# Mamba-2 scan on eight cores: partial sums of y, the masked product and the normalised input kept in PSUM, D x made by channel on GpSimd and turned by TensorE

### Which function is being tuned?

```python
def _mamba2(x, ...):                 # d_inner 512, state 64, 8 heads of 64
    zxbcdt = einsum('bld,ed->ble', x, in_proj_w)
    z, xBC, dt_raw = split(zxbcdt)
    dt = softplus(dt_raw + dt_bias)
    xBC = silu(causal_conv4(xBC) + conv_b)
    xs, Bm, Cm = split(xBC)          # xs: 8 heads x 64
    dA, dtx = exp(dt * -exp(A_log)), dt[..., None] * xs
    def step(h, inp):
        h = dA_t * h + dtx_t * B_t
        return h, einsum('bhpn,bn->bhp', h, C_t)
    y = scan(step) + D_param[None, None, :, None] * xs     # the skip term D x
    y = y * silu(z)
    y = y * rsqrt(mean(y * y) + EPS) * norm_w
    return einsum('ble,de->bld', y, out_proj_w)
def _mlp(x, ...):
    return gelu(x @ fc_w.T + fc_b) @ proj_w.T + proj_b

x = x + 0.5 * ffn_fp4(layernorm(x))
u = layernorm(x)
v = u + _mamba2(layernorm(u) * ln1_w + ln1_b)
x = x + v + _mlp(layernorm(v) * ln2_w + ln2_b)
x = x + 0.5 * ffn_fp4(layernorm(x))
```

### Which lines change?

The skip term is now made before the turn: GpSimd multiplies xs_own, which has channels on partitions, by a factor per channel (d_col, built once by two small ScalarE copies), one chunk ahead. TensorE turns the four pieces into yi, and the mixing's matmuls add to them. The ScalarE copy and the VectorE addition of skip are gone. The sum of y's parts is written to PSUM bank 0 (y_part), the state's update goes to bank 1 (hu) and no longer waits for the reading of yx, the masked product g_mask lies in bank sc, and the MLP's affine result is written over its input in PSUM (banks 6 and 5 for the first pair of tiles) in place of the SBUF tile d_xT. Cut to its core, with the existing helper turn() first:

```diff
         def turn(pe, bank, pieces):
             for n, src in enumerate(pieces):
                 m = pe.matmul(bank[:, n * P:(n + 1) * P], src, ident[:, :], is_transpose=True, start=(n == 0),
                               stop=False, skip_group_check=True)
             return m
...
         taps, cbias = sb("taps", [P, CT, TAPS]), sb("cbias", [P, CT])
-        carry, d_row = sb("carry", [P, 1]), sb("d_row", [P, NH])
+        carry, d_row, d_col = sb("carry", [P, 1]), sb("d_row", [P, NH]), sb("d_col", [P, DT])
         dtb, alog, a_root, a_inf = (sb(n, [P, NH]) for n in ("dtb", "alog", "a_root", "a_inf"))
-        skip = sb("skip", [P, NH, HD])
+        skip = sb("skip", [P, DT, P])
         after, upto, ones = sb("after", [P, P]), sb("upto", [P, P]), sb("ones", [P, P])
...
             H, Hd = mid("H", [NS, NH, HD]), mid("Hd", [NS, NH, HD])
-            g_mask = mid("g_mask", [P, P])
             pre_bt = mid("pre_bt", [P, GROUP, NS])
...
             d_xn, xo = mid("d_xn", [P, PAIR, D]), mid("xo", [P, PAIR, D])
-            d_xT = mid("d_xT", [P, KD, PT])
             d_xT_hi, d_xT_lo = mid("d_xT_hi", [P, KD, PT], F32R), mid("d_xT_lo", [P, KD, PT], F32R)
...
         ip, tr, sc, yx, seg, yi = banks[0:3], banks[2], banks[3], banks[4], banks[5:7], banks[7]
+        y_part, hu = banks[0], banks[1][0:NS, :]
+        g_mask = sc[:, 2 * P:3 * P]
         z_banks = yi, seg[1], yi, ip[1]
...
-        d_tr, d_fc, d_pj = (banks[0:2], banks[3:5]), ((banks[0], banks[5]), (banks[3], banks[5])), (banks[1], banks[4])
+        d_tr, d_fc, d_pj = ((banks[6], banks[5]), banks[3:5]), ((banks[6], banks[5]), (banks[3], banks[5])), (banks[1], banks[4])
...
         z_ready, z_used = sem("z_r"), sem("z_used")
-        skip_x_ready, skip_ready = sem("skip_x"), sem("skip_r")
+        skip_ready, skip_turned, d_col_ready = sem("skip_r"), sem("skip_turned"), sem("d_col_r")
         yT_ready, yhi_ready, ylo_ready, out_ready, x3_ready = (sem(n) for n in ("yT_r", "yhi", "ylo", "out_r", "x3"))
...
+        def skip_factors_act(act):
+            for half in range(2):
+                which = slice(half * HD, (half + 1) * HD)
+                act.activation(d_col[which, :], d_row[which, :].rearrange("p (c two) -> p two c", two=2)[:, half, :], ACT.Copy)\
+                   .then_inc(d_col_ready, 1)
+
         def exponent_act(act):
+            skip_factors_act(act)
             act.wait_ge(const_ready, 2)
...
             pe.wait_ge(bt_ready, ch)
+            pe.wait_ge(mix_ready, ch * 2)
             bT = xs_own[0:NS, CT - 1, tile(ch)]
...
-            act.wait_ge(dtx_ready, ch + 1)
-            act.wait_ge(yg_ready, ch)
-            act.activation(skip[:, :, :], heads(tr), ACT.Copy).then_inc(skip_x_ready, 1)
-
         def front_dve(dve, ch):
...
         def front_pool(pool, ch):
...
                 spread_a_pool(pool, ch + 1)
-            if ch == 0:
-                pool.wait_ge(const_in, 16 * N_CONST)
-            pool.wait_ge(skip_x_ready, ch + 1)
-            pool.tensor_tensor(skip[:, :, :], skip[:, :, :], spread(d_row[:, :], HD), ALU.mult).then_inc(skip_ready, 1)
             if ch + 1 < GROUP:
...
                 pool.tensor_tensor(Hd[:, :, :], H[:, :, :], spread(edec[0:NS, NH:2 * NH], HD), ALU.mult).then_inc(hd_ready, 1)
+                skip_pool(pool, ch + 1)
+
+        def skip_pool(pool, ch):
+            if ch == 0:
+                pool.wait_ge(xs_ready, OWN * CT + CT)
+                pool.wait_ge(d_col_ready, 2)
+            else:
+                pool.wait_ge(skip_turned, ch)
+            pool.tensor_tensor(skip[:, :, :], xs_own[:, 0:DT, tile(ch)], spread(d_col[:, :], P), ALU.mult).then_inc(skip_ready, 1)
...
         def chunk_pe(pe, ch):
...
             pe.wait_ge(z_used, GROUP)
+            pe.wait_ge(skip_ready, ch + 1)
+            turn(pe, yi, [skip[:, ct, :] for ct in range(DT)]).then_inc(skip_turned, 1)
             pe.wait_ge(dtx_ready, ch + 1)
...
                     pe.wait_ge(mix_ready, ch * 2 + (hd // HALF + 1))
-                m = pe.matmul(yi[:, hd * HD:(hd + 1) * HD], mix[:, hd, :], dtx[:, hd, :], start=(hd == 0),
+                m = pe.matmul(yi[:, hd * HD:(hd + 1) * HD], mix[:, hd, :], dtx[:, hd, :], start=False,
                               stop=(hd == NH - 1), skip_group_check=True)
...
                 pe.wait_ge(bt_ready, ch + 1)
-                pe.wait_ge(yx_used, ch + 1)
-                pe.matmul(yx[0:NS, :], bt[:, 0:NS], dtx_end[:, :, :].rearrange("p h e -> p (h e)"), start=True, stop=True)\
+                pe.matmul(hu, bt[:, 0:NS], dtx_end[:, :, :].rearrange("p h e -> p (h e)"), start=True, stop=True)\
                   .then_inc(hu_ready, 1)
...
         def chunk_dve(dve, ch):
-            yc = Chain(dve, y_chain, ch, 2)
+            yc = Chain(dve, y_chain, ch, 1)
             dve.wait_ge(edec_ready, ch + 1)
...
             dve.wait_ge(yx_used, ch + 1)
-            dve.wait_ge(skip_ready, ch + 1)
-            yc.done(dve.tensor_tensor(heads(y), heads(y), skip[:, :, :], ALU.add))
             dve.wait_ge(yi_ready, ch + 1)
-            yc.done(dve.tensor_tensor(y, yi, y, ALU.add))
+            yc.done(dve.tensor_tensor(y_part, yi, y, ALU.add))
             yc.close()
...
             dve.wait_ge(yT_ready, ch)
-            dve.tensor_tensor(yg, y, sz[:, ch, :], ALU.mult).then_inc(yg_ready, 1)
+            dve.tensor_tensor(yg, y_part, sz[:, ch, :], ALU.mult).then_inc(yg_ready, 1)
             if ch + 1 < GROUP:
...
                 dve.wait_ge(hu_ready, ch + 1)
-                dve.tensor_tensor(H[:, :, :], heads(yx[0:NS, :]), Hd[:, :, :], ALU.add).then_inc(h_ready, 1)
+                dve.tensor_tensor(H[:, :, :], heads(hu), Hd[:, :, :], ALU.add).then_inc(h_ready, 1)
...
         def y_norm_pe(pe, ch):
             pe.wait_ge(yg_ready, ch + 1)
-            pe.wait_ge(skip_x_ready, ch + 1)
+            pe.wait_ge(dtx_ready, ch + 1)
             for k in range(DT):
...
-                pe.wait_ge(conv_ready, 2 * CT)
-                pe.wait_ge(z_used, GROUP)
+                pe.wait_ge(decay_ready, GROUP * 2)
             for kt in range(KD):
...
                 dve.wait_ge(d_xt_ready, h * KD + kt + 1)
-                dve.tensor_scalar(d_xT[:, kt, :], d_tr[h][kt][:, 0:PT], ln2_wc[:, kt:kt + 1], ln2_bc[:, kt:kt + 1],
+                dve.tensor_scalar(d_tr[h][kt][:, 0:PT], d_tr[h][kt][:, 0:PT], ln2_wc[:, kt:kt + 1], ln2_bc[:, kt:kt + 1],
                                   ALU.mult, ALU.add).then_inc(d_xa_ready, 1)
...
         def mlp_split_act(act, h):
...
                 act.wait_ge(d_xa_ready, h * KD + kt + 1)
-                act.activation(d_xT_hi[:, kt, :], d_xT[:, kt, :], ACT.Copy).then_inc(d_xhi_ready, 1)
+                act.activation(d_xT_hi[:, kt, :], d_tr[h][kt][:, 0:PT], ACT.Copy).then_inc(d_xhi_ready, 1)
...
         def mlp_split_dve(dve, h):
...
                 dve.wait_ge(d_xhi_ready, h * KD + kt + 1)
-                dve.tensor_tensor(d_xT_lo[:, kt, :], d_xT[:, kt, :], d_xT_hi[:, kt, :].bitcast(F32), ALU.subtract)\
+                dve.tensor_tensor(d_xT_lo[:, kt, :], d_tr[h][kt][:, 0:PT], d_xT_hi[:, kt, :].bitcast(F32), ALU.subtract)\
                    .then_inc(d_xlo_ready, 1)
...
                     pe.wait_ge(low_ready_pool, len(BY_POOL))
-                    pe.wait_ge(decay_ready, GROUP * 2)
             q = h * KFF + n
...
                  ("conv", OWN, 4), ("silu", OWN, 2), ("pre_state", 2), ("pre_state", 3),
-                 ("silu", OWN, 3), ("silu", OWN, 4), ("sums", 0, 0), ("sums", 0, 1),
+                 ("silu", OWN, 3), ("silu", OWN, 4), ("sums", 0, 0), ("sums", 0, 1), ("skip",),
                  ("front", 0), ("once", 1), ("once", 2)]
...
         def chunk(ch):
...
                             spread_a_pool(pool, 0)
+                        elif what == "skip":
+                            skip_pool(pool, 0)
                         elif what == "front":
```

### What does the profiler show before the change?

One profiled execution on the slowest core, in us unless ns is written; L12 is line 12 of the kernel. 1 busy time (PEld: TensorE's weight loads), 2 busy tenths in 40 slices (PEclk: granted clock), 3 DMA queues, 4 the chain that ended last, 5 costly groups with the idle time before them and its releaser, 6 DMA issues.

```text
span 271.2 us, 3630 instructions; the slowest of 8 cores (266.6 to 271.2 us)
## 1 busy us (share of the span) xinstructions
PE 217.9 (80%) x1170; PEld 170.8 (63%) x1170; DVE 202.3 (75%) x423; ACT 146.8 (54%) x312; POOL 145.0 (53%) x205
## 2 busy tenths in 40 slices
PE   0046769699999996996979989999877968968685
PEld 0024557488789895783756346566777967745684
DVE  4799999968979699569788384788954578775571
ACT  2145454547778677689486643314454563614532
POOL 2376767724876859827774453774320154162530
PEclk9999875959999999899999977999799999979999
DMA  6998100000000000000000000000000000000001
GB/s 157 284 342 253 25 0 0 5 0 0 2 0 0 1 2 0 0 1 2 0 0 19 0 2 1 1 2 0 0 2 1 0 2 0 1 0 0 2 19 58
DMA packets 8050, 8.07 MB, mean 30 GB/s; under 512 B 2592, under 2 KB 7200, under 8 KB 8032
## 3 DMA queue, kind: packets, MB, share of 16 engines
q1 hardware_dynamic: 7216, 7.06, 8.9%
q10 hardware_dynamic: 816, 0.79, 1.0%
HBM read 7.19 MB, written 0.52 MB: 28 GB/s over the span
## 4 chain that ended last, share of the span: by engine, by line
PE 32%; DVE 30%; ACT 14%; POOL 12%; issue 9%; DMA 2%; ACTq 1%; SPq 0%; DVEq 0%; POOLq 0%
PE gu L300 6%; PE gu L302 5%; PE gu L301 5%; POOL hq L545 2%; DVE h_room L577 2%; POOL hq L548 2%; DVE h_room L644 2%; DMA w<-in_L_ffn_w_gate 2%; DVE w L403 2%; PE hT_ps L307 2%; DVE gu L317 2%; ACT d_h L1629 2%; DVE gu L619 2%; POOL own_room L1363 1%; ACT h_room L661 1%
## 5 line engine op out<-in xcount | busy, mean ns | idle before, releaser
L300 PE MATMUL gu<-gu_hi,f_xT_hi 128*128 128x512 f32 (+1 forms) x72 | 31.8, 442 | 3.7 <-DVE h_room L644 2.6
L301 PE MATMUL gu<-gu_lo,f_xT_hi 128*128 128x512 f32 (+1 forms) x72 | 30.1, 418 | 0.0
L302 PE MATMUL gu<-gu_hi,f_xT_lo 128*128 128x512 f32 (+1 forms) x72 | 30.0, 417 | 0.0
L545 POOL TENSOR_TENSOR hq<-h_magic,h_room 128x704 f32<-128x704 bf16 (+1 forms) x12 | 18.6, 1547 | 18.3 <-DVE h_room L644 18.3
L531 POOL TENSOR_TENSOR xq<-x_magic,f_xn 128x256 f32<-128x256 bf16 x12 | 8.3, 693 | 25.0 <-DVE f_xn L636 25.0
L300 PE MATMUL xd<-dn_hi,hT_hi 128*128 128x256 f32 x60 | 18.9, 316 | 1.4 <-ACT hT_lo L719 0.7
L300 PEld LDWEIGHTS gu<-gu_hi,f_xT_hi 128*128 128x128 f32 x72 | 15.5, 215 | 7.2 <-DVE h_room L644 3.3
L307 PE MATMUL gu<-ident,wq 128*128 128x128 f32 x24 | 5.4, 368 | 16.7 <-POOL wq L418 15.3
L301 PE MATMUL xd<-dn_lo,hT_hi 128*128 128x256 f32 x60 | 17.4, 290 | 0.0
L302 PE MATMUL xd<-dn_hi,hT_lo 128*128 128x256 f32 x60 | 17.4, 290 | 0.0
L302 PEld LDWEIGHTS gu<-gu_hi,f_xT_lo 128*128 128x128 f32 x72 | 15.5, 215 | 2.6
(11 more groups left out here) (322 smaller groups left out, 778.6 us busy)
## 6 DMA issues: line engine op xcount, KB each, us to landing
in_raw<-in_L_attn_in_proj_w SPq DMA_DIRECT2D x1, 1160.0 KB, 12.4
fc_raw<-in_L_attn_fc_w SPq DMA_DIRECT2D x1, 1024.0 KB, 17.6
pj_raw<-in_L_attn_proj_w SPq DMA_DIRECT2D x1, 1024.0 KB, 18.9
X<-in_L_attn_x ACTq DMA_DIRECT2D x3, 256.0 KB, 12.6
w<-in_L_ffn_w_down SPq DMA_DIRECT2D x2, 352.0 KB, 9.4
out_raw<-in_L_attn_out_proj_w SPq DMA_DIRECT2D x1, 512.0 KB, 15.5
out_x<-X SPq DMA_DIRECT2D x4, 128.0 KB, 1.7
w<-in_L_ffn_w_gate SPq DMA_DIRECT2D x1, 384.0 KB, 3.6
```

The lines of the kernel that those rows point to most:

```text
L300: pe.matmul(out, w_hi, m_hi, start=start, stop=False, skip_group_check=shared)
L301: pe.matmul(out, w_hi, m_lo, start=False, stop=False, skip_group_check=shared)
L302: return pe.matmul(out, w_lo, m_hi, start=False, stop=stop, skip_group_check=shared)
L545: pool.tensor_tensor(hq[:, odd, cols], h_magic[:, odd, cols], h[:, odd, cols], ALU.subtract)\
```

### How long did it take before?

| what | value |
|---|---|
| time, median of 3 runs | 273.07 us (272.73 to 273.19) |
| the profiled execution's own time | 272.96 us |
| its span, slowest core (core 2); all cores | 271.2 us; 266.6 to 271.2 us |
| PE busy | 217.9 us (80%), 1170 instructions |
| PEld busy | 170.8 us (63%) |
| DVE busy | 202.3 us (75%), 423 instructions |
| ACT busy | 146.8 us (54%), 312 instructions |
| POOL busy | 145.0 us (53%), 205 instructions |
| chain that ended last | PE 32%, DVE 30%, ACT 14%, POOL 12%, issue 9% |

### Did it help?

Faster: a run takes 1.3% less time than it did.

The changed kernel takes 269.53 us as the median of 4 runs (267.65 to 270.24), against 272.99 us before: a ratio of 0.9868, 95% interval 0.9842 to 0.9894, so 3.5 us less. The profiled execution is the fastest of the four, 267.65 us; its cores span 263.0 to 265.9 us, against 266.6 to 271.2 us before.

What follows compares the result with a forecast made beforehand. In the scan and the MLP's first split, TensorE's nearly full queue was taken to bound each chunk by program order. About -0.7 us at unchanged clock and -0.6 us for the clock gave 271.8 us, range 269.6 to 273.6 us.

Steps and rivals of the forecast that it cites:

- the weight of the clock: Scan, 155 to 168 us: filling two gaps may end the low clock, worth up to 2.5 us, weighed at a quarter, -0.6 us.
- two idle gaps of TensorE: Chunk 0: 0.83 us before the heads, filled by turns, and 0.51 us before the state update, closed by early xq.
- Chunk 0 at full clock: Scan, chunk 0: turns fill the first gap and xq comes early, about 0.6 us gained.
- The update's wait: Chunk 0: TensorE idles 0.51 us before the state update, waiting for xq behind GpSimd's 1.04 us skip product.
- Chunks 1 and 2: Scan: four turns, about 0.5 us, enter the full queue against a 0.18 us xq wait; about 0.3 us lost in each.
- the removed VectorE addition of 1.46 us: Each chunk: the skip addition runs largely while TensorE works through heads and update, so removal is not worth its length.
- Chunk 3: Mixing and the MLP's start: g_mask and MLP input in PSUM shorten both VectorE steps; less the turns, 0.4 us gained.
- The further 0.3 us: After chunk 3: its removed addition brings y about 1.5 us forward, of which perhaps 0.3 us reaches the end.
- The way to a slower kernel: Whole kernel: turns lengthen every chunk by 0.5 us, low clock stays; 274.0 us, chance 0.16 for slower by over 0.2%.

### Why the direction was right and the time was missed

The time was predicted at 271.8 us with a range of 269.6 to 273.6 us, and came to 269.53 us, just below the range.

**The main cause is TensorE's clock in chunk 0 of the scan.** Before, the granted clock on all eight cores was 0.50 in a part of that chunk (windows of 1 us) and 0.74 to 0.76 on average from 155 to 168 us, and the chunk took 11.96 to 12.28 us. After, the average was 1.00 on every core, and the chunk took 8.23 us. The kernel before with nothing added but four turns of no use (transposes by TensorE) ahead of the chunk's heads (the 16 matmuls with the mixing matrix) kept the clock at 1.00, took 9.53 us for that chunk, and 270.46 us against 273.17 us: 2.7 us of the 3.5 us. (On four cores a second low stretch, at the start of the MLP, went with it, 0.92 us each.) The other way round, the changed kernel made to wait ahead of chunk 0's heads for the second half of the mixing, and with its four turns of the skip term left out there, took 273.37 us with a granted clock of 0.74 to 0.76 from 155 to 168 us; with the same wait and the turns it took 270.41 us at 1.00.

**The step that failed is the weight of the clock.** The prediction named this mechanism and its size, up to 2.5 us (measured: 11.96 to 12.28 us down to 9.53 us in chunk 0, so 2.4 to 2.75 us), but weighed it at a quarter, 0.6 us. The clock stayed up on all eight cores. With the whole 2.5 us the sum would have been 273.07 - 0.7 - 2.5 = 269.9 us. What spoke for more weight was in the trace before: the stretch was low on every core, so it was no chance of one of them, and TensorE was 93 to 99% busy in the 15 us ahead of it (140 to 155 us), so that a lull of under a microsecond stood out.

**Why the clock fell was told too simply.** The prediction had it as two idle gaps of TensorE to be filled, 0.83 us ahead of the heads and 0.51 us behind them, where the state's update waits for xq. The second had no part in the fall: on all eight cores of the kernel before the clock fell during the heads, ahead of that gap. With the useless turns ahead of the heads TensorE idled 0.83 us behind them, and the clock stayed up. And idle time ahead of the heads is not all of it: with 0.87 us given back there and the turns kept, the clock stayed up. With the turns, four matmuls of 128 columns, left out as well, it was 0.74 to 0.76. But added work isn't needed either. With only the change's placements in PSUM, and no turns, the first gap narrowed from 0.83 to 0.39 us, and the clock stayed at 1.00 on all eight cores (270.16 us). So the change guarded against the fall in two ways, by the turns and by the shorter mixing step, and either alone was enough: the skip term's part alone, with its turns and the old mixing step, also stayed at 1.00 (269.98 us). How much lull is needed was not found; the run with the gap and without the turns also idled 0.2 us longer (1.09 us) than the one with them.

**Chunk 0 at full clock** was forecast to gain 0.6 us and gained 1.3 us (9.53 us with the useless turns, 8.23 us with the change). The update's wait was forecast as 0.51 us; with the useless turns the heads start 0.73 us after dtx, against 0.94 before, and take 2.00 us, against 2.12 or more, so they end earlier, and the wait for xq is 0.83 us. The two halves of the change, put in alone, each shorten this chunk: 8.76 us with the skip term's part, 9.09 us with the PSUM part.

**Chunks 1 and 2** were forecast to lose 0.3 us each for the four turns in a full TensorE queue. They went from 9.6 to 9.65 and from 9.16 to 9.65 us, 0.54 us in all against 0.6, but that agreement is mostly luck. The placements in PSUM shorten the first mixing step from 1.12 to 0.68 us; it stands ahead of dtx, so dtx and xq come 0.44 us earlier beside TensorE's queue and the wait for xq goes. On TensorE itself, from the product of the carried state in chunk 1 to that in chunk 2, the time was 9.61 us before, 9.26 us with the PSUM placements alone and 9.65 us with the whole change: the skip term's part, its turns above all, costs 0.39 us and the earlier xq gives 0.35 us back, so 0.04 us is lost and not 0.3. The 0.5 us of chunk 2 is mostly the shift of the mark: dtx of chunk 2 moved forward by 0.44 us, dtx of chunk 3 did not, as the mixing step ahead of it had taken 0.68 us all along. The price of the turns was about right, and what the mixing step gives back was left out. That the removed VectorE addition of 1.46 us is worth nothing like its length was right: with the skip term's part alone chunk 2 took 9.20 us against 9.16.

**Chunk 3** was forecast to gain 0.4 us up to the MLP's first product and lost 0.18 us (6.01 to 6.19 us). The mixing did fall from 1.37 to 0.68 us. But GpSimd, freed of the skip product, began the residual sum xo 0.5 us ahead of dtx's start and not 2.4 us behind it, and so ran beside VectorE's normalisation, which went from 0.73 to 1.69 us and held TensorE for 1.42 us. With the PSUM placements alone, GpSimd made its skip product first, the normalisation took 0.72 us and the stretch 4.83 us. This is the one term of the sum that had the wrong sign: the collision that a freed engine brings was not looked for. The further 0.3 us, for y of chunk 3 coming earlier, came out at 0.24 us: from the MLP's first product to the projection 4.84 us became 4.60 us at full clock. The mixing took 1.12 and 1.37 us beside GpSimd with both operands in SBUF, and 0.68 us beside GpSimd with one of them in PSUM (PSUM placements alone). Why the normalisation slowed down, with a single tensor as its input, no run here shows.

**The rest of the kernel.** The profiled executions differ by more than the medians: the mean span of the eight cores fell from 269.5 to 264.8 us, 4.7 us. From dtx of chunk 0 to the projection of chunk 3 the mean fell from 42.2 to 38.3 us, 3.9 us. Ahead of it 1.4 us were gained, 0.44 us of them in the first mixing step of chunk 0; the rest is not shown to come from the change, as the changed kernel with the gap, which is the same up to there, reached that point 0.8 us later. Behind it 0.6 us were lost (72.3 to 72.9 us): five cores of the profiled execution, against one before, took over 73 us there. Between 198 and 240 us their clock was 0.92, where most cores before had 0.96 to 1.00. This loss need not come with the change either, since the kernel with the gap, the same from there on, took 72.0 us. The row of core 5, in the order stretch, length, engines, clock, DMA:

```profile
198.00:240.00 42.00, 35.60 (x219) 31.73 (x219) 26.51 (x71) 19.00 (x43) 13.86 (x20) 0.92 0.00 1
```

The way to a slower kernel, 274.0 us, supposed that the low clock stays on the same work; it stayed on no core. Its number isn't worked out either: 0.5 us in each of four chunks is 2.0 us, and what takes half of that back isn't said.

### What carries over to other kernels?

Look at the granted clock by stage before pricing a change: where TensorE's clock falls on every core behind a short lull (here to 0.50 behind 0.83 us of idle time), ask whether the change puts work of TensorE into that lull, or shortens it, ahead of the fall. Here either was enough: four turns of no use gained 2.7 us, and narrowing the gap from 0.83 to 0.39 us kept the clock up with no work added. Try such a filler alone, as the rival of any change that gains there, so that the clock's gain is not credited to the rest. And when an operation is taken from an engine's queue, follow what that engine then starts earlier, and beside whom: here 1.4 us of chunk 3 went that way and to the added turns.

### What did the runs show of the hardware?

- Less work made the kernel slower: leaving out 4 of TensorE's matmuls took it from 270.41 to 273.37 us, with 0.2 us more of idle time.
- The granted clock fell to 0.50 behind under 1 us of idle time: 0.83 us idle, then 16 small matmuls, which slowed down while they ran (3.20 us on core 5, against 2.00 us with the useless turns ahead of them).
- Where the idle time lay made a difference: 0.83 us idle ahead of the 16 small matmuls went with the fall, and 0.83 us behind them (with four turns ahead of them), or 0.39 us ahead and 0.66 us behind, did not.
- The fall didn't come at the same instruction on every core. Before, it came during the heads on all eight, but early in them on some (they took 3.20 us on core 5) and late on others (2.12 us on core 2), though all ran the same instructions; after useless work behind the heads the clock returned early on four cores (10.8 us for the chunk) and late on four (12.4 us).
- A VectorE subtraction of d_xT_lo took 0.42 us with one operand in PSUM (0.41 us beside GpSimd, PSUM placements alone), and 0.91 us (1.82 for two) beside GpSimd with both in SBUF. With both in SBUF and GpSimd idle, two took 0.75 us (skip term's part alone), so here the gain is the missing slowdown beside GpSimd and not a faster operand.
